# Two narrow matrix products padded to full rows, and fewer unread products, in a recurrent kernel on TensorE

**Profiler page.** One profiled execution on the slowest core, in us unless ns is written; L12 is line 12 of the kernel. 1 busy time (PEld: TensorE's weight loads), 2 busy tenths in 40 slices (PEclk: granted clock), 3 DMA queues, 4 the chain that ended last, 5 costly groups with the idle time before them and its releaser, 6 DMA issues.

```text
span 1688.9 us, 100732 instructions
## 1 busy us (share of the span) xinstructions
PE 1615.6 (96%) x41341; PEld 1350.9 (80%) x41341; DVE 1328.6 (79%) x8590; ACT 1149.6 (68%) x7851; POOL 11.5 (1%) x12
## 2 busy tenths in 40 slices
PE   2699999999999999999999999999999999999998
PEld 1477788888878888888888888888888888888786
DVE  8688887878878787887878788787878878787674
ACT  1267776776767677676767767676776767667674
POOL 2000000000000000000000000000000000000000
PEclk7799899999999999999999999999999999999998
DMA  5000000000000000000000000000000000000000
GB/s 206 7 4 10 4 4 10 4 13 4 14 4 4 14 4 13 4 13 4 4 13 4 13 4 14 4 4 13 4 14 4 13 4 4 10 7 4 7 4 8
DMA packets 9581, 21.01 MB, mean 12 GB/s; under 512 B 1536, under 2 KB 7712, under 8 KB 8864
## 3 DMA queue, kind: packets, MB, share of 16 engines
q1 hardware_dynamic: 9120, 14.58, 2.5%
HBM read 12.48 MB, written 2.10 MB: 9 GB/s over the span
## 4 chain that ended last, share of the span: by engine, by line
PE 88%; DVE 5%; ACT 5%; issue 1%; DMA 0%; SPq 0%; DVEq 0%
PE gates L355 57%; PE mm_b L497 4%; PE mm_a L311 3%; PE mm_b L330 3%; PE turn_b L436 3%; PE turn_b L497 3%; ACT fold L678 3%; PE mm_b L426 3%; PE mm_a L426 3%; PE mm_a L344 2%; PE mm_b L311 2%; DVE state L919 1%; ACT pace L683 1%; PE mm_a L279 1%; PE mm_b L344 1%
## 5 line engine op out<-in xcount | busy, mean ns | idle before, releaser
L355 PEld LDWEIGHTS gates<-state,wr_h 128*128 128x128 f16 x36864 | 1027.6, 96 | 224.2 <-DVE state L919 200.0
L355 PE MATMUL gates<-state,wr_h 128*128 128x24 f16 x36864 | 1118.8, 178 | 21.4 <-DVE state L919 7.1
L678 ACT ACTIVATE fold<-gates 128x6 f32<-128x6 f32 x2048 | 364.6, 178 | 455.4 <-PE gates L355 432.9
L938 DVE TENSOR_TENSOR_SCAN cells<-fold 128x10 f32<-128x10 f32 x2048 | 364.6, 179 | 231.2 <-ACT fold L678 186.7
L919 DVE SCALAR_TENSOR_TENSOR state<-pace 128x2 f16<-128x2 f32 x2048 | 340.8, 167 | 89.0 <-ACT pace L686 3.1
L686 ACT ACTIVATE pace<-cells 128x2 f32<-128x2 f32 x2048 | 396.0, 205 | 0.2
L683 ACT ACTIVATE pace<-gates 128x2 f32<-128x2 f32 x2048 | 337.3, 165 | 0.0
L927 DVE TENSOR_TENSOR_SCAN state<-pace,state 128x5 f16<-128x5 f32 x2048 | 303.7, 169 | 0.0
L716 ACT ACTIVATE hist<-state 128x8 f16<-128x8 f16 x1024 | 226.2, 221 | 0.3 <-DVE state L927 0.3
L953 DVE COPY fold<-cells 128x4 f32<-128x4 f32 x1024 | 165.0, 161 | 0.0
L436 PE MATMUL turn_b<-w_h,hid_h 128*128 128x256 f16 x768 | 126.1, 276 | 0.8 <-DVE hid_h L988 0.8
(11 more groups left out here) (161 smaller groups left out, 1142.8 us busy)
## 6 DMA issues: line engine op xcount, KB each, us to landing
w_s<-in_w SPq DMA_DIRECT2D x2, 2048.0 KB, 14.6
xt_s<-in_xt SPq DMA_DIRECT2D x16, 128.0 KB, 2.4
x_s<-in_x SPq DMA_DIRECT2D x16, 128.0 KB, 2.0
out<-y_s SPq DMA_DIRECT2D x16, 128.0 KB, 2.0
wq_s<-in_w_gu SPq DMA_DIRECT2D x3, 384.0 KB, 6.7
wr_s<-in_wr SPq DMA_DIRECT2D x1, 768.0 KB, 8.7
wk_s<-in_wk SPq DMA_DIRECT2D x1, 768.0 KB, 9.8
wq_s<-in_w_down SPq DMA_DIRECT2D x2, 352.0 KB, 9.3
```

The costliest lines, as they stand in the source:

```text
L355: return pe.matmul(sums[:, :, :B], wr_h[:, w, k, g * D + m * P:g * D + (m + 1) * P], state[:, s % 2, part, k, :, 1].unsqueeze(1).to_broadc ...
L678: act.activation(fold[:, m * B:(m + 1) * B].rearrange("p b i q -> p b (i q)")[:, :, 4:7], gates[:, m, col:col + 3 * B].rearrange("p (q b) ...
L938: v.tensor_tensor_scan(cells[:, m * B:(m + 1) * B].rearrange("p b i -> p (b i)"), half[:, :, 0], half[:, :, 1], 0.0, ALU.subtract, ALU.mul ...
```

**Old kernel.**

- measured time, median of 3: 1684.02 us (1684.0 to 1687.04)
- profiled execution, its own time: 1690.63 us
- its span: 1688.9 us
- PE / PEld busy: 1615.6 us (96%) / 1350.9 us (80%)
- DVE / ACT busy: 1328.6 us (79%) / 1149.6 us (68%)
- unread products (line 497): 280 into mm_b, 203 into turn_b; the median of one at full clock 376 ns
- granted clock, mean: 0.966
- granted clock, 653 to 655 us (places 49 and 50 of chunk 5): 0.50
- granted clock, 192 to 200 us (chunk 1, from place 6 on): 0.50

**Computes.**

```python
# layer one
gate, y = fp4_linear(h0, w_gate), fp4_linear(h0, w_up)
x = x + fp4_linear(silu(gate) * y, w_down)           # w_down: 256 x 704
# layer two
def step(carry, xp_t):                               # 1024 steps, one after another
    c, h = carry
    f, o, g = jnp.split(xp_t + h @ Wr, 3, axis=-1)
    sf = sigmoid(f)
    c_new = c * sf + (1.0 - sf) * tanh(g)
    h_new = sigmoid(o) * tanh(c_new)
    return (c_new, h_new), h_new
h = relu(x_flat @ w1 + b1)                           # of the expert with the largest logit
out = relu(h @ w2 + b2)                              # b2: 32 x 256, chosen by a one-hot row
x = x + out
```

**Change tried.**

`b2_s` and `oh_t` get 128 rows in place of 32, with zeros in the rows above; the last tile of `hq_t` and of `wdown_t` has its upper 64 rows set to zero; `out_bias` and the last product of `down` then contract 128 rows. VectorE clears the four tiles at the start, and the load of `b2` waits for that. The unread products of places 2 to 9 are gone from the third chunk on (in the second there are two at each place, in place of one), and those of places 33 to 39 from all chunks. At place 49 there is one in place of two, and at 49 and 50 it is issued behind the work of `layer_one`, no longer ahead of it.

```diff
--- before.py
+++ after.py
@@ -82,7 +82,7 @@
         router_h = sb("router_h", [P, 2, KD, E], F16)
         rb_s = sb("rb_s", [P, E])
         b1_s = sb("b1_s", [P, NB])
-        b2_s = sb("b2_s", [E, D])
+        b2_s = sb("b2_s", [P, D])
 
 
         ident = sb("ident", [P, P])
@@ -137,7 +137,7 @@
         cand = sb("cand", [P, E])
         first_i = sb("first_i", [P, 1])
         onehot = sb("onehot", [P, E])
-        oh_t = sb("oh_t", [E, P])
+        oh_t = sb("oh_t", [P, P])
         oh_tb = sb("oh_tb", [P, P], BF16)
         hid = sb("hid", [P, NQ, GRP * P])
         hid_h = sb("hid_h", [P, 2, NQ, GRP * P], F16)
@@ -148,7 +148,7 @@
         in_small, in_w1, in_w2 = sem("in_small"), sem("in_w1"), sem("in_w2")
         in_x, in_xt = sem("in_x"), sem("in_xt")
 
-        consts, cleared, zeroed, ys_ready = sem("consts"), sem("cleared"), sem("zeroed"), sem("ys_ready")
+        consts, cleared, padded, zeroed, ys_ready = sem("consts"), sem("cleared"), sem("padded"), sem("zeroed"), sem("ys_ready")
         squared, var_done, var_ready, root_ready = sem("squared"), sem("var_done"), sem("var_ready"), sem("root_ready")
         wr_high, wr_split = sem("wr_high"), sem("wr_split")
         w_high, w_split, scaled = sem("w_high"), sem("w_split"), sem("scaled")
@@ -230,7 +230,8 @@
             sp.dma_start(router_s[:], router.rearrange("p k e -> p (k e)")).then_inc(in_small, 16)
             sp.dma_start(rb_s[:], router_b).then_inc(in_small, 16)
             sp.dma_start(b1_s[:], b1).then_inc(in_small, 16)
-            sp.dma_start(b2_s[:], b2).then_inc(in_small, 16)
+            sp.wait_ge(padded, 1)
+            sp.dma_start(b2_s[:E], b2).then_inc(in_small, 16)
             sp.dma_start(w1_s[:], w1.rearrange("p k h -> p (k h)")).then_inc(in_w1, 16)
             sp.dma_start(w2_s[:], w2.rearrange("p n d -> p (n d)")).then_inc(in_w2, 16)
             for n in range(1, CH):
@@ -326,8 +327,7 @@
             def down(n, f):
                 if f == 0:
                     pe.wait_ge(hq_kept, 2 * n + 2)
-                rows = rows_of(f)
-                mm = pe.matmul(mm_b[:, :D], hq_t[:rows, f], wdown_t[:rows, f], start=(f == 0), stop=(f == KF - 1))
+                mm = pe.matmul(mm_b[:, :D], hq_t[:, f], wdown_t[:, f], start=(f == 0), stop=(f == KF - 1))
                 if f == KF - 1:
                     mm.then_inc(down_done, 1)
 
@@ -511,20 +511,11 @@
 
                         pe.wait_ge(hid_ready, m * NQ + 3)
                     idle(mm_b, 2)
-                elif c and (2 <= s < 11 or s == 12):
-                    if s == 2:
+                elif c == 1 and 2 <= s < 10 or c and s in (10, 12):
+                    if s == (2 if c == 1 else 10):
 
                         pe.wait_ge(xp_ready, 3 * (c + 1))
-                    idle(mm_b, 2 if s in (10, 12) else 1)
-                elif c and 33 <= s < 40:
-                    if s == 33 and m >= 1:
-                        pe.wait_ge(y_cut, m)
-                    idle(turn_b, 1)
-                elif c and n < CH and s in (49, 50):
-                    if s == 49:
-
-                        pe.wait_ge(x1_ready, n + 1)
-                    idle(mm_b, 2 if s == 49 else 1)
+                    idle(mm_b, 2 if s in (10, 12) or c == 1 else 1)
                 if n < CH:
                     if m >= 0 and s == 42:
 
@@ -533,6 +524,9 @@
 
                         pe.wait_ge(hid_ready, m * NQ + 4)
                     layer_one(n, s)
+                    if c and s in (49, 50):
+
+                        idle(mm_b, 1)
                 if m >= 0:
                     if m >= 1:
                         layer_two_rest(m - 1, s)
@@ -688,7 +682,7 @@
             def keep_onehot(m):
                 act.wait_ge(oh_turned, m + 1)
                 act.activation(oh_tb[:E], turn_a[:E, :P], ACT.Copy)
-                act.activation(oh_t[:], turn_a[:E, :P], ACT.Copy).then_inc(oht_ready, 1)
+                act.activation(oh_t[:E], turn_a[:E, :P], ACT.Copy).then_inc(oht_ready, 1)
 
             def hidden(m, q, part, bk=None):
                 if part == 0:
@@ -750,7 +744,7 @@
                         split_high(split_places.index(s))
                     if s == 2:
                         act.activation(b1_s[:], b1_s[:], ACT.Copy, scale=GATE_SCALE).then_inc(scaled, 1)
-                        act.activation(b2_s[:], b2_s[:], ACT.Copy, scale=GATE_SCALE * W_SCALE).then_inc(scaled, 1)
+                        act.activation(b2_s[:E], b2_s[:E], ACT.Copy, scale=GATE_SCALE * W_SCALE).then_inc(scaled, 1)
                 if m >= 0:
                     if s == 16:
                         keep_onehot(m)
@@ -1024,7 +1018,12 @@
                         finish(m)
 
             v.memset(zeros[:], 0.0).then_inc(cleared, 1)
+
             v.memset(oh_tb[:], 0.0)
+            v.memset(oh_t[:], 0.0)
+            v.memset(hq_t[:, KF - 1], 0.0)
+            v.memset(wdown_t[:, KF - 1], 0.0)
+            v.memset(b2_s[:], 0.0).then_inc(padded, 1)
             clear = linked(v.memset(fold[:], 0.0))
             v.wait_ge(in_cond, 16)
             v.tensor_scalar(ys[:], cond_s[:], D ** -0.5, None, ALU.mult)
```

**Predicted.** The prediction took the loop as bound by its recurrence, not TensorE's busy share. Its terms, 3.6 + 16.0 + 0.5 = 20 us less, gave 1664 us; it stated 1665 us, range 1658 to 1675.

**After the run.** New time over old: 0.9898, so faster.

The changed kernel takes 1668.24 us (median, 1667.08 to 1668.56), the kernel before 1684.94 us beside it. The ratio is 0.9898, with a 95% interval of 0.9881 to 0.9915: 16.7 us less. On another chip the same two took 1670.60 and 1690.04 us, ratio 0.9883 (0.9868 to 0.9898): 19.4 us less.

The account below looks back on a forecast made before the run.

Parts of the forecast that it names:

- Removing 223 unread products: Unread products lie in slack of the recurrence: removing 223, about 84 us busy at 0.376 us each, gains 0 us.
- The clock was to stay at 2.4 GHz where the products were removed: Granted clock holds where products go, since the same load without any had 1.00 from 664.5 to 675 us.
- The danger to it: Clock falls in places 33 to 39: 7 x 15 x 0.3 = 31 us, time about 1695 us; slower had chance 0.04.
- the dip alone staying: If only the clock dip behind place 48 stays, the time is about 1678 us; no chance of its own given.
- The narrow products were to give back: Places 47 and 48: excess over 1.52 us put down to the 64-row and 32-row products, 30 x 0.12 = 3.6 us.
- Keeping the clock up: Behind place 48, full rows keep 2.4 GHz: 0.66 + 0.48 us in each of 14 chunks, 16.0 us.
- The clock was to fall only where both narrow products follow each other: Clock falls right behind the two narrow products in each chunk looked at, not in chunk 0 with only one.
- Chunk 1's stretch at 1.2 GHz: Places 6 to 12 of chunk 1, 0.5 us in excess, which two unread products per place should end.
- The sum: Whole loop: 3.6 + 16.0 + 0.5 = 20 us less, 1664 us.

**Why the prediction was nearly right, and where it missed.**

The main cause of the gain: two matrix products that contract 64 and 32 rows stood in neighbouring places of each of 14 chunks (a place is one of the 1024 steps of the recurrence with its background work, a chunk 64 of them); behind them TensorE's granted clock fell from 1.00 to 0.50 (2.4 to 1.2 GHz) for some 3 us in 13 of 16 chunks, and the narrow products also made their own two places 0.12 us longer each (1.64 to 1.52). Padding them to 128 rows ended both: alone it took the time from 1690.36 to 1671.33 us (0.9890), nearly all that the full change gives (0.9883, 1690.04 to 1670.60).

Point by point:

- **Removing 223 unread products, 84 us of busy time, was counted as 0 us.** It held to about 1 us. The 15 places of a chunk that lost them, with place 40 behind them, are 0.047 us per chunk shorter, 0.6 us over 13 chunks, and the one product fewer at place 49, with the new order there, gave 0.04 us per chunk, 0.5 us. The loop is bound by the recurrence: in such a place the next weight loads waited 0.15 us for the state with the unread product, and 0.37 us in a place without one, both 1.52 us long. TensorE was busy for 96% of the span and not the limit.
- **The clock was to stay at 2.4 GHz where the products were removed, as in places that ran the same load without them.** It did, in places 2 to 9 and 33 to 39 of every chunk from the second on. The danger to it was also overpriced: a place at 1.2 GHz was to cost 0.3 us there, but the seven places at 1.2 GHz in chunk 1 of the kernel before are 0.45 us too long in all, six of them by 0.02 to 0.03. So half the clock has no fixed price per place: behind the narrow products it cost 1.01 us over three places. (Of the prediction's other way to miss, the dip alone staying, the sum gives 1664 + 16 = 1680 us and not 1678.)
- **The narrow products were to give back 30 x 0.12 = 3.6 us.** The places' lengths give 3.2 us in chunks 2 to 14 (3.289 to 3.042 us for the two places) and about 0.4 us in the first two; in the last chunk, where the 32-row product stands alone at place 42, that place and the next fell by 0.31 us. With only one of the two padded, the other's place still took 1.65 us at a granted clock of 1.00, so this cost is not the clock's. The timeline shows it at both ends of the product: a narrow one begins 1.02 us after its place (1144.65 to 1145.67 us) and a wide one 0.94 (1129.68 to 1130.62), and the next place begins 0.62 us after a narrow one and 0.57 after a wide one. The Trainium skill, page "TensorEngine Tiling (Array Packing)", section "Tiling Modes", says under key properties that changing the tiling mode drains TensorE. If a product of 32 or 64 rows between products of 128 is such a change, these 0.08 and 0.05 us would fit; no run here shows that it is the drain.
- **Keeping the clock up was to give 16.0 us, 14 chunks of 1.14 us. This was the mis-sized term: it was 13.7 us.** Chunk 1 (the second, as they are counted from 0) was among the 14, but its place 49 took 1.52 us and place 50 1.57 already: the clock didn't fall there. In the other 13, places 49 to 51 fell by 1.05 us (5.623 to 4.573), and with the padding alone by 1.01 (to 4.615): the clock gave 13.1 us, and 0.5 came from the new order. One chunk, read at 1.14 us, stood for all.
- **The clock was to fall only where both narrow products follow each other.** This was drawn from the first chunk, which has only the wider one, and it held: with only the 32-row product padded, and with only the 64-row one padded, the clock stayed at 1.00 behind them in every chunk (1673.85 and 1674.25 us against 1690.36). But the pair does not bring a fall each time: the second chunk has both products and kept 1.00 behind them.
- **Chunk 1's stretch at 1.2 GHz in places 6 to 12 was counted as 0.5 us.** Padding alone left it there, with 98.10 us for the chunk; with the new placing it is gone, with 97.58.
- **The sum was 20 us, the measured gain 16.7.** On another chip the gain was 19.4 us (1690.04 to 1670.60), close to the 18.8 us that the lengths of all 1024 places, read from the traces, add up to. The sum was read from an execution that took 1690.63 us, 5.7 us above the median of before on the first chip, and the places that were counted belong to that execution. The new kernel differs less between the chips (1668.24 and 1670.60) than the old one (1684.94 and 1690.04). Part of that is a chip on which everything is a little faster: places that the change does not touch are 0.17% shorter in the changed kernel's trace from the first chip, about 2.7 us over the loop, which covers the changed kernel's difference of 2.4 us. It leaves some 2.4 of the old kernel's 5.1 us. Fewer clock falls on the first chip would explain these, which isn't shown, since there is no trace of before from a run of 1684 us.

What lowers the clock is shown only in part. The Trainium skill, page "TensorE: Matmul & The Clock Gate", Part 1, section "What's actually happening", says that the clock is granted by how busy TensorE has been recently, with 1.2 and 2.4 GHz as the two states. The trace shows both levels, yet TensorE's busy time was 2.00 of 2.00 us in the stretches ahead of a fall, so the profile's busy share does not say when it comes. That a little more work would do was tested in one form and fell: with one more unread product behind the 32-row one, 1690.71 us against 1690.04, and the clock at 0.50 as before in 13 chunks. Nor does the amount of unread work alone decide: with fewer unread products, placed anew, and both narrow ones kept, four chunks of 13 had no fall. That the rows in use count fits the runs with padding, but a late start or a change of shape on TensorE comes and goes with the rows in each of them. Which of these the chip reacts to stays open; no kernel here kept the narrow shape's late starts and full rows apart.

The new order at places 49 and 50 was not forecast as a part of its own. Alone, with both narrow products kept, it took the time from 1690.36 to 1680.60 us: the clock fell in 9 chunks and not in 13, and where it fell it made places 50 and 51 long (1.87 to 2.16 and 1.60 to 1.78 us), no longer 49 too. Beside the padding little of that is left to gain, since the clock no longer falls: only 0.04 us per chunk at places 49 to 51 and the half us of chunk 1.

**What to carry to other kernels.**

Look at the granted clock in stretches of a few us, all along the span, before TensorE's busy share is believed: here a mean of 0.98 in a chunk hid one fall that cost 1.01 us. A product that contracts fewer than 128 rows can cost more than its columns say, at its start, behind it and in the clock; zeros in the missing rows made the product no longer here (0.69 us narrow, 0.68 us padded). Before counting a saving as one of TensorE, ask whether it waits in that place; in this loop, bound by a recurrence, 84 us of its work were worth about 1 us.

**What the runs showed of the hardware that was not expected.**

- A product with 512 columns behind two narrow ones does not keep the clock up, while the missing rows of either one do: 1690.71 us against 1673.85 and 1674.25.
- The same program has the clock fall in some chunks and not in others: 9 of 13 with narrow products and the new order, all in one execution. A fall that began behind place 48 lasted some 3 us and cost 1.01 us; seven places at 1.2 GHz in the second chunk cost 0.45 us in all.
- Two unread products ahead of two transposes delay the next place by 0.05 us at full clock (1.57 against 1.52 us).
- The kernel before takes 0.3% longer on two chips than on the first (1690.0 and 1690.4 against 1684.9), the changed one 0.14% on one of them (1670.6 against 1668.2).
